# Deformable sampling in a two-block vision kernel: five of the nine points of the sixth group sampled by dense chunks

**Profiler page.** The page is one execution under the profiler, slowest core; times in us unless marked ns, Lnnn a source line. Parts: engine busy times, 40 slices in busy tenths (PEclk is TensorE's granted clock), DMA queues, the critical chain, the costliest instruction groups (busy, mean ns, idle before and its releaser), DMA issues.

```text
span 2507.5 us, 50507 instructions
## 1 busy us (share of the span) xinstructions
PE 2017.7 (80%) x14856; PEld 1862.0 (74%) x14856; DVE 1841.2 (73%) x4230; ACT 992.1 (40%) x3062; POOL 1750.0 (70%) x1805
## 2 busy tenths in 40 slices
PE   3688875888888888888888888888888888888576
PEld 2577875777778877788887777787877877778455
DVE  6676776887778878787777877877777877774435
ACT  1133432444444443344444433444444434344332
POOL 4777777777777777777777777777777777770015
PEclk7898897888988888888988888888989888889678
DMA  8922222222222222222222222222222222221020
GB/s 162 256 60 61 67 67 62 66 62 65 67 67 66 66 67 61 67 61 66 67 67 66 66 67 61 66 61 62 61 61 61 59 62 62 62 63 53 27 94 29
DMA packets 224927, 175.14 MB, mean 70 GB/s; under 512 B 151061, under 2 KB 188522, under 8 KB 224860
## 3 DMA queue, kind: packets, MB, share of 16 engines
q0 software_dynamic: 58112, 119.47, 16.5%
q1 hardware_dynamic: 166748, 54.84, 9.3%
HBM read 144.72 MB, written 30.18 MB: 70 GB/s over the span
## 4 chain that ended last, share of the span: by engine, by line
POOL 63%; issue 22%; PE 9%; DVE 4%; ACT 1%; DMA 1%; POOLq 1%; DVEq 0%; ACTq 0%; SPq 0%
POOL got L870 61%; POOL sorted_rows L853 1%; PE Y L1749 1%; PE DGB L1588 1%; PE Z L1687 1%; DVE made L1052 1%; PE Y L1700 1%; PE Z L1729 1%; PE N L1729 1%; PE N L1816 1%; PE DGB L1639 1%; PE N L1798 1%; ACT prob L1528 0%; DVE got L1142 0%; PE DGB L1734 0%
## 5 line engine op out<-in xcount | busy, mean ns | idle before, releaser
L870 POOL DMA_INDIRECT got<-patches,rank x1728 | 1675.1, 969 | 550.5 <-issue 526.2
L1052 DVE TENSOR_TENSOR made<-TW,tent 128x1152 f32<-128x1152 f32 x512 | 692.2, 1353 | 105.3 <-PE DGB L1588 94.2
L1588 PE MATMUL DGB<-ident,made 128*128 128x128 f32 x4608 | 681.8, 300 | 25.0 <-issue 10.8
L1588 PEld LDWEIGHTS DGB<-ident,made 128*128 128x128 f32 x4608 | 601.8, 158 | 40.7 <-issue 26.0
L1464 ACT ACTIVATE hid<-Z,b 128x128 f32<-128x128 f32 x1024 | 288.4, 371 | 213.3 <-PE Z L1687 213.3
L1639 PE MATMUL DGB<-ident,got 128*128 128x128 f32 x1728 | 281.8, 320 | 97.3 <-DVE got L1142 96.0
L1639 PEld LDWEIGHTS DGB<-ident,got 128*128 128x128 f32 x1728 | 237.0, 166 | 121.6 <-issue 57.0
L1700 PE MATMUL Y<-w,hid 128*128 128x128 f32 x2048 | 275.8, 278 | 7.0 <-ACT hid L1464 2.9
L1142 DVE TENSOR_TENSOR got<-got,TW 128x1152 f32<-128x1152 f32 x192 | 258.1, 1344 | 31.2 <-DMA got<-patches,rank 31.2
L1687 PE MATMUL Z<-xt_m,w 128*128 128x128 f32 x2048 | 271.5, 279 | 0.5 <-ACT xt_m L1446 0.5
L1700 PEld LDWEIGHTS Y<-w,hid 128*128 128x128 f32 x2048 | 254.4, 193 | 17.6 <-issue 9.4
(11 more groups left out here) (278 smaller groups left out, 2620.0 us busy)
## 6 DMA issues: line engine op xcount, KB each, us to landing
got<-patches,rank POOLq DMA_INDIRECT x1728
vwin<-vpad SPq DMA_DIRECT2D x320, 40.0 KB
patches<-arena SPq DMA_DIRECT2D x92, 96.0 KB
sorted_rows<-KT SPq DMA_DIRECT2D x8, 645.0 KB
w<-in_L_ffn_w SPq DMA_DIRECT2D x2, 2048.0 KB
patches<-w SPq DMA_DIRECT2D x24, 128.0 KB, 4.0
vpad<-vt SPq DMA_DIRECT2D x128, 16.0 KB
out<-rec SPq DMA_DIRECT2D x32, 64.0 KB
```

Of the source, the lines that this page charges most:

```text
L870: pool.indirect_dma_start(out=got[:, q, j * PATCH:(j + 1) * PATCH], out_offset=None, in_=patches[0:(q + 1) * PATCHES, :] if first else tab ...
L1052: v.tensor_tensor(made[:, n % MADE, :].rearrange("p (k y x) -> p k y x", k=K, y=CHUNK), weighed.rearrange("p (k y) -> p k y", k=K)[:, :, c ...
L1588: ins = pe.matmul(DGB[:, n % 2 * P:(n % 2 + 1) * P], made[:, n % MADE, k * P:(k + 1) * P], ident[:, :], is_transpose=True, start=(k == 0), ...
```

**Timings so far.**

| | before |
|---|---|
| time, median of 3 | 2505.03 us |
| the profiled execution, its span | 2509.3 us, 2507.5 us |
| granted TensorE clock, mean of the span | 0.864 of full speed |
| PE (TensorE) busy | 2017.7 us, 80% |
| DVE (VectorE) busy | 1841.2 us, 73% |
| ACT (ScalarE) busy | 992.1 us, 40% |
| POOL (GpSimd) busy | 1750.0 us, 70% |
| chain that ended last, by engine | POOL 63%, issue 22%, PE 9%, DVE 4% |
| VectorE makes a chunk, L1052, 128x1152 | 512 times, mean 1353 ns, 692.2 us |
| VectorE multiplies a group's patches, L1142, 128x1152 | 192 times, mean 1344 ns, 258.1 us |
| TensorE looks up the values, L1598 | 1024 matmuls, 148.2 us |
| TensorE sums a group's patches, L1639 | 1728 matmuls, 281.8 us |

**Reference program.**

```
v      = (ln(x) @ v_w + v_b)            -> [4, 32, 32, G=8, C=32]
deform = (ln(x) @ qd_w + qd_b + prior) * sigmoid(ln(x) @ qs_w + dscale) * 6
weights = ln(x) @ qw_w + qw_b           -> one per group and point, K=9 points
px, py = x + deform_x, y + deform_y
samp   = bilinear sample of v[b, :, :, g] at (py, px), zero outside the image
out    = sum over k of samp * weights;  x = x + out.reshape(.., 256) @ out_w + out_b
```

**Modification.** Five of the nine points of group 6 (the last that was gathered) are taken out of the gathers: 49 indirect DMAs per tile in place of 54, and this group's mix and its accumulating transposes go over four patches. The five points become a third dense set with eight chunks of five points, ahead of the two old sets: 24 chunks per tile in place of 16. They go at three chunks in two steps. `made` has three buffers in place of two. The third set has its own tent pass and eight `look` matmuls; the value copy `v_now` is 96 wide in place of 64. In the second half of a slot, the first of two chunks of a step is summed ahead of `down(e)`.

```diff
-QJ = K
+KD = 5
+POINTS_OF = [K] * (NQ - 1) + [K - KD]
+DENSE_OF = [KD, K, K]
+CHUNKED = len(DENSE_OF) * CHUNKS
-DC = (G - DG) * C
+DC = (G - DG + 1) * C
-MADE = 2
+MADE = 3
...
+                def chunks(s):
+                    a, b = (2 * s, 2 * s + 2) if final else (3 * s // 2, 3 * (s + 1) // 2)
+                    return range(min(a, CHUNKED), min(b, CHUNKED))
...
+                def alone(s):
+                    return not final and s >= 8 and len(chunks(s)) == 2
+                def flow_early(s):
+                    if alone(s):
+                        dense("sum", i, chunks(s)[0], freed_by(s))
...
                 def flow(s):
...
-                    elif s < 15 and not (final and s > 10):
-                        dense("make", i, s + 1)
+                    else:
+                        for n in chunks(s + 1):
+                            make(n)
                     if s in at:
                         conv("mix", i, at.index(s))
...
-                    elif s < 8 or not final:
-                        dense("sum", i, s, mixed)
-                        if s % 2:
-                            dense("copy", i, s // 2)
+                    for k, n in enumerate(mine):
+                        if k or not alone(s):
+                            dense("sum", i, n, None if k else freed_by(s))
+                        if n % 2:
+                            dense("copy", i, n // 2)
...
                 def beside(e, early):
                     if early:
+                        flow_early(8 + e)
...
-                    for j in range(QJ):
-                        at = q * QJ + j
+                    for j in range(POINTS_OF[q]):
+                        at = q * K + j
                         pool.indirect_dma_start(
...
-                    for k in range(K):
+                    points = DENSE_OF[n // CHUNKS]
+                    for k in range(points):
                         ins = pe.matmul(DGB[:, n % 2 * P:(n % 2 + 1) * P], made[:, n % MADE, k * P:(k + 1) * P],
-                                        ident[:, :], is_transpose=True, start=(k == 0), stop=(k == K - 1))
+                                        ident[:, :], is_transpose=True, start=(k == 0), stop=(k == points - 1))
```

More of the change, by code:

```diff
@@ L182, in build @@
         rank = sb("rank", [P, SRING, GJ], U32)
-        spot = sb("spot", [P, SRING, 3, 2 * K])
+        spot = sb("spot", [P, SRING, 3, sum(DENSE_OF)])
         mv_p = sb("mv_p", [P, NT, 2])
         rs_p = sb("rs_p", [P, NT])
-        got = sb("got", [P, NQ, QJ * PATCH])
-        tent = [sb(f"tent{g}", [P, 2, K, W]) for g in range(2)]
+        got = sb("got", [P, NQ, K * PATCH])
+        tent = [sb(f"tent{g}", [P, 2, n, W]) for g, n in enumerate(DENSE_OF)]
         made = sb("made", [P, MADE, K * P])
-        spread = sb("spread", [P, 2 * CHUNKS, P])
+        spread = sb("spread", [P, CHUNKED, P])
         v_dense = sb("v_dense", [P, NT, DC])
@@ L302, in build @@
         tokens_out = sem("tokens_out")
-        got_q = [Landed(sem(f"got_{q}"), QJ, ahead=0) for q in range(NQ)]
+        got_q = [Landed(sem(f"got_{q}"), POINTS_OF[q], ahead=0) for q in range(NQ)]
         setup = sem("setup")
@@ L314, in build @@
         place_t = Steps(sem("place_t"), "xT offs")
[L315 to L320, removed]
+        tent_v = [Steps(sem(f"tent{g}_v"), "apart weigh") for g in range(len(DENSE_OF))]
+        tent_s = [Steps(sem(f"tent{g}_s"), "abs tent") for g in range(len(DENSE_OF))]
+        dense_v = Steps(sem("dense_v"), " ".join(f"m{n}" for n in range(CHUNKED)))
+        dense_t = Steps(sem("dense_t"), " ".join(f"k{n}" for n in range(CHUNKED)))
+        dense_s = Steps(sem("dense_s"), "s0 s1 now " + " ".join(f"s{n}" for n in range(2, CHUNKED // 2)))
+        look_t = Steps(sem("look_t"), "A B C")
         look_s = Steps(sem("look_s"), "out")
@@ L366, in slot, with freed_by, make @@
                 at = MIXED if not final else (1, 4, 6, 9, 11, 13)
+                def chunks(s):
+                    a, b = (2 * s, 2 * s + 2) if final else (3 * s // 2, 3 * (s + 1) // 2)
+                    return range(min(a, CHUNKED), min(b, CHUNKED))
+                def freed_by(s):
+                    return (conv_s.done(f"c{NQ - 1}", i - 1) if s == 0 else
+                            conv_s.done(f"c{at.index(s - 2)}", i) if s - 2 in at else None)
+                def alone(s):
[3 more added lines that the diff above has]
+                        dense("sum", i, chunks(s)[0], freed_by(s))
+                def make(n):
+                    if n in (CHUNKS, 2 * CHUNKS):
+                        dense("weigh", i, n // CHUNKS)
+                    dense("make", i, n)
                 def flow(s):
-                    mixed = (conv_s.done(f"c{NQ - 1}", i - 1) if s == 0 else
-                             conv_s.done(f"c{at.index(s - 2)}", i) if s - 2 in at else None)
-                    if s == 2:
+                    if s == 0:
                         dense("apart", i, 1)
-                    if s == 3:
+                    if s == (2 if final else 3):
                         dense("now", i, None, i + TB - 1 if val else last)
-                    if s == 7:
-                        dense("weigh", i, 1)
-                    if s == 10 and not final:
+                    if s == (4 if final else 6):
+                        dense("apart", i, 2)
+                    if s == 11 and not final:
                         dense("apart", i + 1, 0)
@@ L381, in flow @@
                         places("blend", i + 1)
-                    if final and 7 <= s <= 10:
-                        dense("make", i, 2 * s - 6)
-                        dense("make", i, 2 * s - 5)
-                    elif s < 15 and not (final and s > 10):
-                        dense("make", i, s + 1)
-                    elif not final:
-                        dense("make", i + 1, 0)
+                        dense("make", i + 1, 0)
+                    elif final:
+                        for n in range(2 * s + 1, min(2 * s + 3, CHUNKED)):
+                            make(n)
+                    else:
+                        for n in chunks(s + 1):
+                            make(n)
                     if s in at:
                         conv("mix", i, at.index(s))
+                    mine = list(chunks(s))
                     if s - 1 in at:
[L392 to L396, removed]
-                    elif s < 8 or not final:
-                        dense("sum", i, s, mixed)
-                        if s % 2:
-                            dense("copy", i, s // 2)
+                        conv("gather", i, at.index(s - 1), (mine[0] if mine else CHUNKED) + alone(s))
+                    for k, n in enumerate(mine):
[3 more added lines that the diff above has]
+                            dense("copy", i, n // 2)
                     if s - 1 in at:
-                        conv("copy", i, at.index(s - 1), (s if s < 8 else min(15, 2 * s - 7)) if final else s)
+                        conv("copy", i, at.index(s - 1), mine[-1] if mine else CHUNKED - 1)
                 def first_half(e):
@@ L512, in beside @@
                         dense("look", i, 0, i - 3 if att else -1)
+                        dense("look", i, 1, i - 3 if att else -1)
                         if final:
-                            dense("look", i, 1, i - 3)
+                            dense("look", i, 2, i - 3)
                     if e == 7:
@@ L556, in beside @@
                         else:
-                            dense("look", i, 1, i - 3 if att else -1)
+                            dense("look", i, 2, i - 3 if att else -1)
                         if place:
@@ L727, in _ @@
                   for q in range(CORNERS)],
-                (ow_d[0:DC, :], out_w[DG * C:G * C, :]), (ow_d[DC:DC + 1, :], out_b.unsqueeze(0)),
+                (ow_d[0:DC, :], out_w[G * C - DC:G * C, :]), (ow_d[DC:DC + 1, :], out_b.unsqueeze(0)),
                 (rows[:, :], bproj.unsqueeze(0)),
@@ L923, in values @@
                     v.tensor_tensor(v_dense[:, bass.ds(t, 1), :].rearrange("p o f -> p (o f)"),
-                                    CV[:, P + DG * C:P + VW], vb[:, DG * C:VW], ALU.add).then_inc(*s("dense"))
+                                    CV[:, P + VW - DC:P + VW], vb[:, VW - DC:VW], ALU.add).then_inc(*s("dense"))
             def places(part, t, before=None):
@@ L990, in places @@
                     v.wait_ge(*d("rank", t))
-                    v.tensor_scalar(sp3[:, 0:2, :], p2[:, :, GJ:GK], 1.0, None, ALU.mult).then_inc(*s("spot"))
-                    v.tensor_scalar(sp3[:, 2:3, :], osb[:, 3 * GK + GJ:4 * GK].unsqueeze(1), 1.0, None,
+                    v.tensor_scalar(sp3[:, 0:2, :], p2[:, :, GJ - KD:GK], 1.0, None, ALU.mult).then_inc(*s("spot"))
+                    v.tensor_scalar(sp3[:, 2:3, :], osb[:, 3 * GK + GJ - KD:4 * GK].unsqueeze(1), 1.0, None,
                                     ALU.mult).then_inc(*s("spotw"))
@@ L1029, in dense @@
```

(56 more changed lines are left out.)

**Estimate beforehand.** GpSimd bounds the old kernel, TensorE the new: 66 us of work plus 2 to 3 us of waits, a 68.5 us tile, gains about 64 us over 32 tiles, less a few in the last slot: 2445 us, range 2365 to 2530.

**Outcome.** Run time went up by 8.2%.

| | before | after |
|---|---|---|
| time, median | 2507.56 us (8 runs) | 2713.66 us (8 runs, 2707.78 to 2714.56) |
| ratio | | 1.0817, 95% interval 1.0805 to 1.0829 |
| span of the profiled execution | 2507.5 us | 2707.8 us |
| granted TensorE clock, mean | 0.864 | 0.901 |

What follows compares the result with a forecast made beforehand.

Steps and rivals of the forecast that it cites:

- GpSimd set the pace, at 1.27 us a gather: On GpSimd before the change: 969 ns plus 305 ns between issues per gather; 54 and one scatter make about 70.5 us a tile.
- the prediction's 204 us: On GpSimd: five gathers fewer take 6.4 us from a tile, saving 204 us over 32 tiles; the other engines must follow.
- 66 us of work in a tile: On TensorE: nearly 60 us of work plus 6.3 us net for new transposes and look-ups, making it the new limit.
- 53 + 6 us: On VectorE: eight new products at about 5/9 of 1353 ns add 6 us to some 53 us; fits, but tightly.
- The look-ups in this sum: On TensorE: eight more look-ups, at 148.2/1024 each, add 1.2 us per tile.
- 2 to 3 us of waits left: On TensorE: of 10.7 us of waits per tile, 2 to 3 us stay, giving a tile of 68.5 us.
- 10.7 us of waiting: On TensorE before the change: its five largest wait rows, 42.9 us in four tiles, 10.7 us per tile.
- an earlier scatter: On the GpSimd queue: VectorE's 4.9 us wait per tile for the scatter should end earlier with five gathers fewer.
- The way to the other side: Chains through VectorE lengthen with its queue, 6 us of waits stay, tile 72 us, 2553 us; chance of slower 0.26.
- The granted clock rose as the prediction thought it might: On TensorE: denser work may raise the granted clock above 0.864, adding to the gain; no size given.

**Why the prediction was wrong.**

The table shows busy time of TensorE and VectorE over four steady tiles of each kernel, and what is left as idle time. The lines it is worked out from (us of the window; PE, PEld, DVE, ACT, POOL busy; granted clock; DMA), in order: before, after, five gathers fewer alone, the changed kernel with the chunks at two per step and then one:

```profile
1600.00:1881.00 281.00, 237.81 (x1787) 220.81 (x1787) 220.41 (x505) 118.22 (x371) 213.61 (x222) 0.88 0.22 62
```

```profile
1600.00:1915.00 315.00, 257.82 (x1990) 241.99 (x1989) 242.87 (x542) 129.05 (x395) 190.89 (x201) 0.91 0.20 54
```

```profile
1600.00:1860.00 260.00, 228.41 (x1773) 214.60 (x1773) 217.39 (x498) 118.72 (x369) 192.18 (x202) 0.92 0.20 60
```

```profile
1600.00:1898.00 298.00, 254.00 (x1977) 235.22 (x1976) 241.40 (x537) 126.71 (x394) 190.78 (x198) 0.91 0.20 55
```

| us per tile (a quarter of the window) | tile | TensorE busy | TensorE idle | VectorE busy | VectorE idle |
|---|---|---|---|---|---|
| before | 70.2 | 59.5 | 10.8 | 55.1 | 15.1 |
| five gathers fewer, nothing added | 65.0 | 57.1 | 7.9 | 54.3 | 10.7 |
| after | 78.7 | 64.5 | 14.3 | 60.7 | 18.0 |
| after, chunks at two per step, then one | 74.5 | 63.5 | 11.0 | 60.4 | 14.1 |

- **That GpSimd set the pace, at 1.27 us a gather, was right.** With five gathers per tile left out and nothing in their place the kernel took 2339.45 us, 168 us less; the prediction's 204 us were the bound, and the other engines let 82% of it through. The Trainium skill, Perfetto Trace Analysis, "Identifying the Most-Contended Engine", takes the engine of highest occupancy for the bottleneck, and judges TensorE by its share of peak arithmetic and its weight loads, not by how long its matmuls are busy. This trace does not agree: before the change GpSimd had 70%, VectorE 73% and TensorE's weight loads 74%, and it was GpSimd, whose 305 ns between two issues no occupancy counts.
- **The added work was sized well.** TensorE was to have 66 us of work in a tile and has 64.5, at a somewhat higher clock (0.91 in these tiles, 0.88 before). VectorE was to have 53 + 6 us and has 60.7; its 53 were 55.1 already, and the set added 5.6. The look-ups in this sum were mispriced, without much effect: a look-up is two matmuls in the trace, so eight are 16 records of 145 ns, 2.3 us and not 1.2, but measured they added 0.6 us of busy time per tile (148.2 to 166.1 us over 32 tiles).
- **The step that failed is "2 to 3 us of waits left".** The prediction knew TensorE's 10.7 us of waiting for a late scatter and short chains through VectorE, and expected an earlier scatter and more chunks in between to fill most of it. The wait for the scatter did go, but TensorE's waiting grew to 14.3 us: 64.5 + 14.3 = 78.8 us, the tile as measured. Even with five gathers fewer and nothing added 7.9 us of waiting stayed. In four tiles of after TensorE waits 24.5 us for two steps of the experts' routing on VectorE (15.3 before), 14.3 us for ScalarE's copies of summed chunks (no such row before), 10.6 us for a norm on VectorE (7.3 before) and 5.7 us for the mixes (9.2 before). The sum had no term for the copies. More work on VectorE does lengthen such chains: with four fifths of the set's products left out, one wait for the routing fell from 74.9 to 30.8 us over the span and the one for the norm from 73.0 to 41.4 us. Each engine runs its instructions in the order of the program, so new work fills only the waits that it stands in. The way to the other side was named (waits stay, VectorE's queue grows), but priced at 6 us of waiting and 2553 us.
- **The main cause of the slowdown:** the third dense set costs 374 us (2339.45 to 2713.66), more than twice the 168 us that its five gathers gave back. Without the five gathers a tile is 65.0 us, of which TensorE works 57.1 us and waits 7.9. The set adds 7.4 us of work per tile to TensorE and lengthens its waits by 6.4 us, and the tile grows by their sum, 13.7 us; VectorE's work grows by 6.4 us. With four fifths of the set's points left out on TensorE alone the time fell by 41 us, on VectorE alone by 87 us, on both by 168 us. The instructions themselves did not slow down: VectorE's product of nine points took 1353 ns before and 1352 after, a gather 969 and 956.
- **A good part of that is the order and not the amount.** With all work kept and the 24 chunks laid out at two per step in the first half of a slot and one in the second, where the experts run, the kernel took 2586.68 us, 127 us less. Moving one square root ahead of a copy gave 45 us by itself. TensorE's waits for copies of summed chunks fell from 110.3 to 7.8 us in the other order; that these are the rest of the 127 us was not tested. Even so the kernel stays 3.1% slower than before: a tile of 74.5 us against 70.2.
- **What stays open.** With one of the set's five points on both engines, in the given order, the kernel took 2545.18 us, 206 us above 2339.45. TensorE waits 154.7 us there for copies of summed chunks (1.6 us without the set), and no run took these waits away. With ScalarE's copies of the third set reading a constant 142.5 us of them stayed and the time was 2563.24 us; more than half of it is one wait of 2.7 us per tile, for a copy that stands behind two table loads of 1.28 us on ScalarE. Moving the square root gave nothing there (2553.67 us). Whether the other order and the thinner work add up was not tried, so the 374 us can't be split cleanly into order and work.

The granted clock rose as the prediction thought it might (0.864 to 0.901), but that denser TensorE work raised it is not shown: with five gathers fewer and nothing added it rose as well, to 0.896.

**What to carry to other kernels.**

When one engine sets the pace, the idle time of the others is not a budget: run the kernel once with the leading engine's work cut and nothing added, and see what idle time stays. Where engines wait for each other in a fixed order, work added to two of them can lengthen a tile by nearly the sum of both (7.4 and 6.4 us of work made 13.7 us here), and in another order by less (9.5 us). When a schedule changes its rhythm, look at which copies now stand ahead of short instructions that another engine waits for, such as a square root and its table load, and at which sums now follow so closely that the second must wait for the copy of the first; and try keeping the extra pieces out of the half that is already full.

**What the runs showed of the hardware that was not expected.**

Taking transposes of chunks from TensorE lowered the clock that it was granted. With 1024 of them fewer and all else kept, the mean fell from 0.901 to 0.849, and once more from 0.901 to 0.871 where VectorE's products were cut already. It is no rule for all work: with five gathers and their 160 transposes left out of the kernel before, the clock rose from 0.864 to 0.896. The records of the granted clock hold two levels only, full and half (2.4 and 1.2 GHz). Other transposes, whose number did not change, took longer, while the experts' matmuls did not. The sums of patches and the experts' first matmuls, after and then with fewer transposes (busy us, mean ns, idle before):

```profile
L1664 PE MATMUL DGB<-ident,got 128*128 128x128 f32 x1568 | 266.3, 327 | 102.3 <-DVE got L1165 55.5
...
L1712 PE MATMUL Z<-xt_m,w 128*128 128x128 f32 x2048 | 268.4, 277 | 0.5 <-ACT xt_m L1469 0.5
```

```profile
L1665 PE MATMUL DGB<-ident,got 128*128 128x128 f32 x1568 | 291.8, 348 | 157.7 <-DVE got L1165 112.0
...
L1713 PE MATMUL Z<-xt_m,w 128*128 128x128 f32 x2048 | 267.1, 276 | 0.5 <-ACT xt_m L1469 0.5
```

So the time at the lower clock falls more on the patches' transposes, ahead of which TensorE was idle for 102.3 and then 157.7 us, than on the experts' matmuls (0.5 us), and a saving on transposes is partly given back: 80 us of busy time were saved where 1024 x 146 ns = 150 us were taken out. The Trainium skill, TensorE: Matmul & The Clock Gate, Part 4, says that the full clock does not engage for transposes. This trace does not agree. Here are the chunks' transposes of after in two stretches (us of the window; PE and PEld busy; granted clock; DMA):

```profile
1710.30:1713.30 3.00, 2.40 (x18) 1.93 (x18) 1.00 0.14 44
1667.00:1673.50 6.50, 3.58 (x17) 3.79 (x18) 0.50 0.39 114
```

In the first, 18 transposes ran at the full clock, at 133 ns of busy time each; in the second 17 ran at half of it, at 211 ns.
